# Adjacency cells laid in DRAM in the order of their loads

## The diff under test

`adj_cells` becomes one flat tensor in which the loads follow each other in the order in which they are issued. Inside a load's piece the cells of one partition lie side by side, so each partition reads 2 KB times the number of cells from one address on. Where the slots of a load are neighbours in `store` (stride 1), source and target are given as one run per partition; otherwise the access keeps one run of 2 KB per cell and partition. Cells that are loaded again lie in DRAM twice. The order of loads, the slots and the waits are those of before.

```
+    firsts = list(accumulate([len(x.cells) for x in loads], initial=0))
-    adj_d = nc.dram_tensor("adj_cells", [STEPS, PAIRS, P, CELL], f32, ...)
+    adj_d = nc.dram_tensor("adj_cells", [firsts[-1] * P * CELL], f32, ...)
...
-            for load in loads:
+            for turn, load in enumerate(loads):
...
-                r, g = load.cells[0]
-                count = len(load.cells)
-                src = adj_d[r, g:g + count] if load.kind == "row" else adj_d[r:r + count, g]
+                src = adj_d[firsts[turn] * P * CELL:firsts[turn + 1] * P * CELL].rearrange("(p c e) -> p c e", p=P, e=CELL)
+                dst = cells_of(load).rearrange("p c a w -> p c (a w)")
+                if len(load.slots) > 1 and load.slots[1] - load.slots[0] == 1:
+                    src = src.rearrange("p c e -> p (c e)")
+                    dst = flat[:, load.slots[0] * CELL:(load.slots[-1] + 1) * CELL]
...
-                sp.dma_start(cells_of(load).rearrange("p c a w -> p c (a w)"), src.rearrange("c p e -> p c e")).then_inc(signal, 16)
+                sp.dma_start(dst, src).then_inc(signal, 16)
...
-            "adj_cells": np.ascontiguousarray(cells).reshape(STEPS, PAIRS, P, CELL),
+            "adj_cells": np.concatenate([np.stack([cells[cell] for cell in x.cells], axis=1).reshape(-1) for x in loads]),
```

More of the change, by code:

```diff
@@ L19 @@
 from contextlib import ExitStack
+from itertools import accumulate
 CORES = 8
@@ L260, in graph_layers @@
     nc = bass.Bass("TRN2", target_bir_lowering=False)
-    adj_d = nc.dram_tensor("adj_cells", [STEPS, PAIRS, P, CELL], f32, kind="ExternalInput").ap()
     own_d = nc.dram_tensor("adj_own", [PIECES, P, PIECE_K * OWN], f32, kind="ExternalInput").ap()
@@ L271, in graph_layers @@
     loads, work, slot_of, free_after, last_load = place()
+    firsts = list(accumulate([len(x.cells) for x in loads], initial=0))
+    adj_d = nc.dram_tensor("adj_cells", [firsts[-1] * P * CELL], f32, kind="ExternalInput").ap()
     summable = [x for x in loads if x.kind in ("row", "column")]
@@ L933 @@
     nc = graph_layers()
+    loads = place()[0]
     x, adj = np.asarray(x), np.asarray(adj)
@@ L939 @@
         xs = rolled(x, first, 0)
-        cells = a[:N - OWN].reshape(STEPS, W, PAIRS, STEP_T, P).transpose(0, 2, 4, 3, 1)
+        cells = a[:N - OWN].reshape(STEPS, W, PAIRS, STEP_T, P).transpose(0, 2, 4, 3, 1).reshape(STEPS, PAIRS, P, CELL)
         own = a[N - OWN:].reshape(OWN, PIECES, PIECE_K, P).transpose(1, 3, 2, 0)
         maps.append({
-            "adj_cells": np.ascontiguousarray(cells).reshape(STEPS, PAIRS, P, CELL),
+            "adj_cells": np.concatenate([np.stack([cells[cell] for cell in x.cells], axis=1).reshape(-1) for x in loads]),
             "adj_own": np.ascontiguousarray(own).reshape(PIECES, P, PIECE_K * OWN),
```

## What the kernel has to compute

```
h = relu(layernorm(x))
a = adj + eye(n);  d = rsqrt(sum(a, axis=1))
x = x + (d[:, None] * a * d[None, :]) @ (h @ weight) + bias
h = relu(layernorm(x))
sens = exp(-(1 / adj - 1) ** 2 / 0.5)
x = x + where(adj < 1, sens, 0) @ (h @ W + B)
```

## Where the time went without the edit

| | |
|---|---|
| median of 3 runs | 402.65 us (401.39 to 402.96) |
| the profiled execution | 401.57 us, span 400.0 us on its slowest core |
| spans of the 8 cores | 390.8 to 400.0 us |
| granted TensorE clock, mean of each core | 0.915 to 0.935 |
| TensorE busy / VectorE / ScalarE | 338.8 / 241.2 / 157.2 us |
| read from DRAM, mean rate | 83.36 MB, 209 GB/s over the span |
| loads of cells by size | 31 of 1024 KB, 16 of 768 KB, 35 of 512 KB, 27 of 256 KB |
| median from issue to landing of a 1024 KB load of cells | 18.2 us |

### One profiled run, no edit

One profiled execution on the slowest core, in us unless ns is written; L12 is line 12 of the kernel. 1 busy time (PEld: TensorE's weight loads), 2 busy tenths in 40 slices (PEclk: granted clock), 3 DMA queues, 4 the chain that ended last, 5 costly groups with the idle time before them and its releaser, 6 DMA issues.

```text
span 400.0 us, 4656 instructions; the slowest of 8 cores (390.8 to 400.0 us)
## 1 busy us (share of the span) xinstructions
PE 338.8 (85%) x1172; PEld 204.9 (51%) x1172; DVE 241.2 (60%) x361; ACT 157.2 (39%) x359; POOL 16.3 (4%) x20
## 2 busy tenths in 40 slices
PE   4992692886978799997999789979989968999996
PEld 2881340442446377663644537746544546656552
DVE  0379538768586879787766369858443854512330
ACT  3243030020312303330302806999799899512200
POOL 1000000000000000000000000000130530100000
PEclk9997597796989899999999969989998995999999
DMA  7999999999999999999284999199750210000000
GB/s 198 301 320 283 280 323 278 331 295 306 280 313 273 332 295 322 293 322 325 92 224 128 305 321 329 48 308 327 251 224 0 54 52 2 28 0 2 0 1 26
DMA packets 40377, 83.92 MB, mean 210 GB/s; under 512 B 2208, under 2 KB 2720, under 8 KB 39328
## 3 DMA queue, kind: packets, MB, share of 16 engines
q1 hardware_dynamic: 38192, 74.19, 59.7%
q10 hardware_dynamic: 2160, 9.44, 7.6%
HBM read 83.36 MB, written 0.26 MB: 209 GB/s over the span
## 4 chain that ended last, share of the span: by engine, by line
PE 31%; DMA 25%; SPq 21%; ACT 11%; issue 7%; DVE 4%; ACTq 1%; DVEq 0%
SPq L406 20%; DMA store<-adj_cells 17%; DMA store<-adj_own 8%; PE bank L558 7%; PE bank L503 7%; PE bank L484 6%; PE bank L489 3%; ACT store L635 2%; PE bank L549 2%; ACT store L632 2%; PE bank L535 2%; PE bank L541 2%; PE bank L529 1%; ACT dstep L609 1%; DVE col_sum L802 1%
## 5 line engine op out<-in xcount | busy, mean ns | idle before, releaser
L484 PE MATMUL bank<-store,support 128*128 128x512 f32 x272 | 136.3, 645 | 28.5 <-DMA store<-adj_cells 25.6
L484 PEld LDWEIGHTS bank<-store,support 128*128 128x128 f32 x272 | 54.8, 207 | 87.9 <-issue 86.8
L489 PE MATMUL bank<-store,support 128*128 128x256 f32 x352 | 85.4, 390 | 5.2 <-ACT support L621 5.2
L489 PEld LDWEIGHTS bank<-store,support 128*128 128x128 f32 x352 | 68.0, 196 | 25.6 <-issue 17.7
L758 DVE TENSOR_TENSOR row_part<-row_part,store 128x1024 f32<-128x1024 f32 x42 | 51.5, 1225 | 21.8 <-DMA store<-adj_cells 19.1
L595 ACT ACTIVATE degree<-bank 128x2 f32<-128x2 f32 (+1 forms) x15 | 2.5, 168 | 156.1 <-PE bank L466 156.1
L503 PE MATMUL bank<-store,support 128*128 128x512 f32 x64 | 35.0, 700 | 10.0 <-DMA store<-adj_own 7.5
L834 DVE TENSOR_TENSOR own_sum<-own_sum,store 128x512 f32<-128x512 f32 x30 | 21.8, 726 | 14.7 <-DMA store<-adj_own 12.2
L503 PEld LDWEIGHTS bank<-store,support 128*128 128x128 f32 x64 | 13.8, 225 | 29.7 <-issue 29.6
L558 PE MATMUL bank<-store 128*128 128x512 f32 x64 | 28.5, 592 | 0.0
L714 POOL TENSOR_TENSOR store<-store,bias 128x512 f32<-128x512 f32 x8 | 15.0, 1881 | 328.9 <-DMA store<-x_tiles 328.9
(11 more groups left out here) (75 smaller groups left out, 297.3 us busy)
## 6 DMA issues: line engine op xcount, KB each, us to landing
store<-adj_cells SPq DMA_DIRECT2D x31, 1024.0 KB, 18.2
store<-adj_cells SPq DMA_DIRECT2D x35, 512.0 KB, 13.6
store<-adj_cells SPq DMA_DIRECT2D x16, 768.0 KB, 15.7
store<-adj_own ACTq DMA_DIRECT2D x8, 1024.0 KB, 8.9
store<-adj_cells SPq DMA_DIRECT2D x27, 256.0 KB, 13.6
store<-x_turned SPq DMA_DIRECT2D x8, 256.0 KB, 6.2
store<-x_tiles SPq DMA_DIRECT2D x5, 256.0 KB, 2.6
store<-x_tiles ACTq DMA_DIRECT2D x3, 256.0 KB, 8.6
```

The source lines that it names most:

```text
L484: last = pe.matmul(bank[j][:, :].rearrange("p (h w) -> p h w", w=W), support[:, k, :], cut, start=first, stop=False, skip_group_check=True)
L489: last = pe.matmul(bank[j][:, half], support[:, k, :], store[:, slot, a, :], start=first and n == 0, stop=False, skip_group_check=True)
```

## Timing with the edit

The edit saved 2.7% of the run time.

The changed kernel takes 391.57 us (389.49 to 393.29, 4 runs) against 402.8 us for the kernel before (401.39 to 403.06, 4 runs): a ratio of 0.9726, 95% interval 0.9673 to 0.9779. It is faster by about 11 us. The profiled execution took 389.49 us, its span on the slowest core is 387.9 us (400.0 before).

The account below looks back on a forecast made before the run. The prediction took the kernel to be bound by its loads from 30 to 190 us, at full DMA engines. Better DRAM order would take about 2 us off 402.65, giving 400.5 us, range 389 to 406.

Parts of the forecast that it names:

- side branch near 390: From 30 to 190 us: if locality mattered much, 330 GB/s instead of 303, some 13 us shorter; no chance of its own.
- the loads bind the first part: From 30 to 190 us: DMA engines 0.98 to 0.99 busy at 297 to 309 GB/s; only a higher load rate helps.
- neither the length of a run nor a contiguous source buys rate: Own pieces in 8 KB runs moved 0.247 MB per per cent, cells 0.258; transfers held by bytes, not runs.
- better order in DRAM gives 1 to 2% of rate: Loads from 30 to 190 us: estimated 1 to 2% more rate, saving about 2 to 3 of 160 us.
- the idle time of TensorE leaves room for the gain to pass on: From 30 to 190 us: TensorE's 37 us idle lets faster loads shorten the kernel, though later slots wait for its products.
- the sum: Whole kernel: 402.65 us less about 2 us from faster loads, near 400.5 us.
- long runs of cells might delay the own pieces: Own pieces' landings of 9.35, 11.24, 10.68 us: each two us later gives about 407 us; slower overall had chance 0.20.

## Afterwards

### Why the prediction was right in direction and range, and wrong in size

The main cause of the outcome: the loads of the first part move faster, 329 instead of 297 GB/s from 30 to 110 us, at DMA engines that were full before and after. Of these 32 GB/s, 18 to 20 come from the addresses and 12 to 14 from the joined runs. With one contiguous piece per load but runs of 2 KB, the kernel moved 317 GB/s and took 0.9845 of the time before; with the joined runs as well, 329 GB/s and 0.9726. The forecast of 400.5 us missed by 9 us; the measured time lies in its range of 389 to 406 us because the range reached down to a side branch near 390, and that is partly luck, as over a third of the gained rate came by the length of the runs, which the forecast had put at nothing.

- **That the loads bind the first part, and that only a higher rate there can shorten the kernel:** right. In the versions timed, the time goes down as that rate goes up, from 402.8 us at 297 GB/s to 389 to 392 us at 329 to 330.
- **That neither the length of a run nor a contiguous source buys rate, since the own pieces with their 8 KB runs moved 0.247 MB per per cent of engine time and the cells 0.258:** this step failed. Those two numbers came from 170 to 250 us, in which both queues used the same engines, with the engines partly idle (80.1% busy), and the one queue also carried small transfers of weights; they did not compare long runs with short ones under like load. The trace of before has a better stretch: from 175 to 190 us the engines are full and one own piece (1 MB of a core's own rows) passes beside the cells, without small transfers (packets, MB, share).

```profile
q1 hardware_dynamic: 2009, 3.90, 79.7%
q10 hardware_dynamic: 144, 1.05, 20.3%
```

That is 0.052 MB per per cent in runs of 8 KB against 0.049 in runs of 2 KB, 6% more; on the other seven cores the same two lines give 8 to 21% more. Measured on the same loads of cells, four of 1 MB into neighbouring slots, runs of 2 KB moved 307 GB/s before (mean of the cores), joined runs of 8 KB 334, and with each such load split into two transfers of 2 KB runs it was 306 again. So split, the kernel moved 315 GB/s from 30 to 110 us instead of 329 and took 0.9832 of the time before instead of 0.9695 to 0.9773.
- **That better order in DRAM gives 1 to 2% of rate:** too small, the term that was mis-sized. Order alone gave 315 to 317 instead of 297 GB/s, 6 to 7%. A sign stood in the trace of before, in stretches shorter than the forecast used: by the bytes moved so far, the column loads of steps 1 and 2, which bring cells of one grid column that lie 4 MB apart, arrive from 64 to 74 and from 85 to 95 us, and these stretches move less than the 297 of the whole.

```profile
64.00:74.00 10.00, 2.41 (x3) 1.17 (x4) 7.88 (x9) 0.00 (x0) 0.00 (x0) 0.58 0.98 279
85.00:95.00 10.00, 4.46 (x14) 2.69 (x13) 7.75 (x9) 0.00 (x0) 0.00 (x0) 0.89 1.00 283
```

After the change the same loads arrive from 57 to 66 and from 78 to 86 us; one of the three loads in each has joined runs there:

```profile
57.00:66.00 9.00, 3.36 (x4) 1.52 (x5) 8.17 (x10) 0.00 (x0) 0.00 (x0) 0.55 0.99 323
78.00:86.00 8.00, 4.83 (x16) 2.73 (x15) 7.14 (x8) 0.00 (x0) 0.00 (x0) 1.00 0.98 329
```

The last column, at a full DMA share, rose from 279 and 283 to 323 and 329 GB/s. With one contiguous piece per load and no run joined, the same loads already moved 316 and 319:

```profile
60.00:69.00 9.00, 2.13 (x3) 1.13 (x4) 7.07 (x9) 0.00 (x0) 0.00 (x0) 0.58 1.03 316
81.00:89.00 8.00, 3.71 (x13) 2.12 (x12) 5.84 (x7) 0.00 (x0) 0.00 (x0) 0.98 1.00 319
```

So the addresses do most of it there. That the round step itself matters is shown by the kernel before with 4 KB of unused space behind each row of cells: 310 GB/s and 0.9907 of the time. The Trainium skill, "DMA: Bandwidth & Descriptors", section "Latency and other measured facts", says that copies whose partitions stand 4 MiB apart in DRAM run at half rate and that 4 KiB of padding restores it all. Here the 4 MB stand between the cells of one partition rather than between partitions; the padding helped, but brought only 13 of the 18 to 20 GB/s that the new addresses bring, and the measurement decides.

- **That the time would be near 390 us if the stretch from 30 to 190 us moved 330 instead of 303 GB/s:** this side branch came near in time, 391.57 us, though not as it was worked out. The rate was 329 GB/s from 30 to 110 us only; from 110 to 190 us it was 292, as the queue, now ahead, waited for slots. And the branch named locality alone, which brought 315 to 317.
- **That the idle time of TensorE leaves room for the gain to pass on:** right in the main. In the mean of the 8 cores the span shrank by 10.9 us, of which 8.4 us are less idle time of TensorE. The other 2.6 us are shorter products, which the sum had not named: the granted clock rose from 0.79 to 0.83 between 30 and 110 us. On the slowest core, whose clock had been the lowest of the eight, they are 6.6 of 12.1 us, and the mean of the largest group of products fell from 645 to 621 ns.
- **That long runs of cells might delay the own pieces and make the kernel slower, about 407 us:** did not come; this time lay outside the stated range, too. The median from issue to landing of an own piece rose from 8.9 to 9.9 us, but TensorE's wait for them went from 7.5 to 7.0 us on the slowest core, and from 6.5 to 6.8 us in the mean of the 8. The two waits, before and then after (us in total, times, longest):

```profile
PE bank L503 <- DMA store<-adj_own: 7.5, 4, 3.8
```

```profile
PE bank L507 <- DMA store<-adj_own: 7.0, 3, 3.5
```

Still open: why padding alone recovers less than contiguous pieces, why row loads, four cells of one grid row, gained with it too, and what limits the engines at 2 KB runs.

### What to carry to other kernels

A DMA share near 1 says that the engines are occupied, not that they move what they can (279 to 340 GB/s here, at shares of 0.98 to 1.00): compare the GB/s of stretches of equal share, load by load, before calling a transfer bound by bytes. Lay data in DRAM so that each partition's part of a load is one run on both sides, which also keeps a round step of megabytes out of the source; shuffling the pieces among themselves left the rate at 330 GB/s. Read a gain on all cores before saying what it is made of: the slowest core alone put over half of it on shorter products, the mean of the 8 cores a quarter.

### What the runs showed of the hardware

With full engines on all 8 cores, runs of 2 KB moved 315 to 317 GB/s from 30 to 110 us (core 2) in three arrangements without the 4 MB step, one of which kept 12 loads with joined runs of two or three cells, and 297 with it; with 30 of the 109 loads joined to runs of up to 8 KB the rate was 329 to 330 in five runs of four kernels. In one stretch of 1 MB loads, 24 to 36 us, the means over the cores were 302 to 319 GB/s at 2 KB in five kernels, 307 in the kernel before, and 332 to 339 at 8 KB in the other five runs. The Trainium skill, "DMA: Bandwidth & Descriptors", section "Specifications", gives 512 B as the smallest transfer for line rate; in this kernel runs of 2 KB still fell short of runs of 8 KB in that stretch, 319 GB/s at the most against 332 at the least, and the measurement decides.

Laying a partition's cells side by side without joining their runs (512 B of unused space between them) gave 315 GB/s, no more than whole blocks 256 KB apart (317). Unused space of 512 B between runs of 2 KB, in the loads whose runs do not join, cost nothing that shows (330 GB/s).
